# A complex feed-forward as three real products of sums and differences, in place of four

**Profiler page.** One profiled execution on the slowest core, in us unless ns is written; L12 is line 12 of the kernel. 1 busy time (PEld: TensorE's weight loads), 2 busy tenths in 40 slices (PEclk: granted clock), 3 DMA queues, 4 the chain that ended last, 5 costly groups with the idle time before them and its releaser, 6 DMA issues.

```text
span 2610.9 us, 46759 instructions; the slowest of 8 cores (2588.1 to 2610.9 us)
## 1 busy us (share of the span) xinstructions
PE 2337.4 (90%) x16408; PEld 1110.8 (43%) x16408; DVE 1229.7 (47%) x1680; ACT 1424.8 (55%) x1755; POOL 413.2 (16%) x410
## 2 busy tenths in 40 slices
PE   3759989999888998999964799999998799999997
PEld 2324434444334444444433344444433344444443
DVE  4747756666425442222324466666654544313233
ACT  5329979999942333222207399999999233322221
POOL 5038800000003331111120000000000233201111
PEclk8779989999988999999986899999999899999999
DMA  7444430003512210111134110100040312011111
GB/s 180 76 139 131 126 66 18 17 15 65 123 49 82 73 73 26 50 48 56 49 94 140 29 42 15 40 18 17 16 115 1 119 67 81 33 41 49 49 49 73
DMA packets 61743, 166.63 MB, mean 64 GB/s; under 512 B 13522, under 2 KB 29906, under 8 KB 59604
## 3 DMA queue, kind: packets, MB, share of 16 engines
q1 hardware_dynamic: 51028, 119.60, 13.4%
q0 software_dynamic: 10496, 44.05, 8.1%
HBM read 130.04 MB, written 39.85 MB: 65 GB/s over the span
## 4 chain that ended last, share of the span: by engine, by line
PE 75%; DVE 8%; POOL 4%; issue 4%; DMA 3%; ACT 3%; SPq 2%; DVEq 0%; ACTq 0%; POOLq 0%
PE ps L441 40%; PE ps L539 27%; PE ps L527 8%; DMA arena<-x 2%; PE ps L445 2%; POOL arena L389 1%; DVE bnst L773 1%; POOL arena L387 1%; SPq L197 1%; DMA arena<-bexp 1%; ACT arena L1020 1%; SPq L215 1%; DVE arena L818 1%; POOL arena L396 0%; DMA arena<-wqkv_a 0%
## 5 line engine op out<-in xcount | busy, mean ns | idle before, releaser
L441 PE MATMUL ps<-arena 128*128 128x512 bf16 (+1 forms) x5392 | 1211.0, 383 | 55.0 <-DVEq L766 15.6
L1066 ACT ACTIVATE arena<-ps 128x1024 bf16<-128x1024 f32 x1024 | 1006.4, 1026 | 193.2 <-PE ps L527 180.5
L539 PE MATMUL ps<-arena 64*128 64x512 bf16 (+1 forms) x7296 | 909.2, 359 | 30.4 <-DMA arena<-wqkv_a 12.4
L441 PEld LDWEIGHTS ps<-arena 128*128 128x128 bf16 x5392 | 498.7, 100 | 617.0 <-issue 99.5
L539 PEld LDWEIGHTS ps<-arena 64*128 64x128 bf16 x7296 | 371.8, 94 | 488.7 <-issue 387.3
L527 PE MATMUL ps<-arena 64*128 64x512 bf16 x2048 | 412.5, 384 | 46.1 <-DMA arena<-arena 25.9
L1012 ACT ACTIVATE rstd<-mv,cpool 128x1 f32<-128x1 f32 x128 | 37.4, 293 | 350.5 <-DVE mv L777 288.2
L896 DVE RECIPROCAL arena<-arena 128x512 f32<-128x512 f32 x64 | 214.6, 3353 | 7.0 <-DVE arena L891 0.5
L773 DVE BATCH_NORM_STATS2 bnst<-arena 128x6 f32<-128x512 f32 x256 | 164.6, 685 | 87.9 <-DMA arena<-x 43.4
L445 PE MATMUL ps<-identb,arena 128*128 128x128 bf16 x1024 | 87.3, 235 | 131.0 <-ACT arena L1041 89.2
L527 PEld LDWEIGHTS ps<-arena 64*128 64x128 bf16 x2048 | 121.2, 95 | 162.6 <-issue 117.3
(11 more groups left out here) (108 smaller groups left out, 1273.0 us busy)
## 6 DMA issues: line engine op xcount, KB each, us to landing
arena<-x SPq DMA_DIRECT2D x64, 512.0 KB, 4.1
arena<-arena SPq DMA_DIRECT2D x512, 32.0 KB, 1.9
xscr<-arena SPq DMA_DIRECT2D x32, 512.0 KB, 2.6
arena<-xscr SPq DMA_DIRECT2D x32, 512.0 KB, 3.2
out<-arena SPq DMA_DIRECT2D x32, 512.0 KB, 2.6
arena<-wqkv_a POOLq DMA_DIRECT2D x8, 1536.0 KB, 13.3
arena<-aexp POOLq DMA_DIRECT2D x32, 256.0 KB, 3.3
arena<-bexp POOLq DMA_DIRECT2D x32, 256.0 KB, 3.7
```

The source lines that it names most:

```text
L441: return t.matmul(out, lhsT, rhs, start=(c == 0), stop=(c == last), skip_group_check=True)
L539: i = t.matmul(banks[w], l_[hf * 64:hf * 64 + 64, :], r_[hf * 64:hf * 64 + 64, :], start=start, stop=stop, tile_position=(hf * 64, 0), ski ...
L1066: c.activation(out=bv(O_P + (k % 6) * 2048, 1024), in_=ps[:, b * 512:(b + 2) * 512], func=AF.Exp, scale=0.125).then_inc(sem["ex"], 1)
```

**Old kernel.**

| | before |
|---|---|
| device time, median of 3 runs | 2631.65 us (2614.13 to 2785.74) |
| profiled execution | 2612.53 us |
| span of its slowest core (core 6) | 2610.9 us |
| spans of its 8 cores | 2588.1 to 2610.9 us |
| mean granted TensorE clock, core 6 | 0.951 |
| TensorE matmul busy | 2337.4 us (90%) |
| VectorE busy | 1229.7 us (47%) |
| ScalarE busy | 1424.8 us (55%) |
| GpSimd busy | 413.2 us (16%) |
| chain that ended last | PE 75%, DVE 8%, POOL 4%, issue 4%, DMA 3%, ACT 3% |

**Task.**

```python
x = x + attn_a(layernorm(x))      # 16 heads, rotary
x = x + ffn(layernorm(x))
x = x + attn_b(layernorm(x))      # one head of 1024, decay mask
x = x + ffn(layernorm(x))

def ffn(x):
    W_real = unfold_tt(G1_R, G2_R)    # [512, 512]
    W_imag = unfold_tt(G1_I, G2_I)
    x_real, x_imag = split(x, 2, axis=-1)
    out_real = x_real @ W_real.T - x_imag @ W_imag.T + bias_real
    out_imag = x_real @ W_imag.T + x_imag @ W_real.T + bias_imag
    return concatenate([out_real, out_imag], axis=-1)
```

**Patch.** The feed-forward keeps three matrices of 512 x 512 in place of the 1024 x 1024 one: W_real, -(W_real + W_imag) and W_imag - W_real. With s = x_real + x_imag, TensorE computes x_imag @ -(W_real + W_imag), x_real @ (W_imag - W_real) and s @ W_real, 4 matmuls each; out_real is the third plus the first, and out_imag the third plus the second. VectorE computes s from the transposed tile and adds the products to the row in two additions: two banks at once, and then the third product to both halves. The third product has a PSUM bank of its own: bank 5 in the middle stage, where both kinds of transposes now use bank 4, and one of the two score banks in the last stage. The build on GpSimd goes over the same 32 pairs of factors in another order, and waits for the store of a bias row whose place it reuses.

```diff
-    mscr = nc.dram_tensor("mscr", [128, 8, 1024], BF16, kind="Internal").ap()
+    mscr = nc.dram_tensor("mscr", [128, 4, 1536], BF16, kind="Internal").ap()
...
-                    acc, prod = fv(O_XR + 8192, 512), fv(O_XR + 10240, 512)
+
+                    g_.wait_ge(sem["bbs"], 16)
+                    real, imag, prod = fv(O_R4 + 28672, 512), fv(O_XR + 8192, 512), fv(O_XR + 10240, 512)
                     j = 0
-                    for var in range(2):
-                        for kc in range(4):
+                    for kc in range(4):
+                        for var in range(2):
+                            acc = (real, imag)[var]
                             for c in range(4):
...
-                                        vv, kk, cc = jj // 16, jj // 4 % 4, jj % 4
+                                        kk, vv, cc = jj // 8, jj // 4 % 2, jj % 4
...
-                            b = var * 4 + kc
-                            o1, o2 = bv(O_R, 512), bv(O_R + 1024, 512)
-                            if b:
-                                g_.wait_ge(sem["ms"], 32 * b)
-                            g_.tensor_copy(out=o1, in_=acc).then_inc(sem["mo"], 1)
-                            g_.tensor_scalar(out=o2, in0=acc, scalar1=1.0 - 2.0 * var, scalar2=None, op0=ALU.mult).then_inc(sem["mo"], 1)
-                            g_.wait_ge(sem["mo"], n.up("mo", 2))
-                            at = 512 * var
-                            g_.dma_start(out=mscr[:, kc, at:at + 512], in_=o1).then_inc(sem["ms"], 16)
-                            g_.dma_start(out=mscr[:, 4 + kc, 512 - at:1024 - at], in_=o2).then_inc(sem["ms"], 16)
+                        o1, o2, o3 = bv(O_R, 512), bv(O_R + 1024, 512), bv(O_R4 + 30720, 512)
+                        if kc:
+                            g_.wait_ge(sem["ms"], 48 * kc)
+                        g_.tensor_copy(out=o1, in_=real).then_inc(sem["mo"], 1)
+                        g_.tensor_tensor(out=prod, in0=real, in1=imag, op=ALU.add).then_inc(sem["mm"], 1)
+                        g_.tensor_tensor(out=o3, in0=imag, in1=real, op=ALU.subtract).then_inc(sem["mo"], 1)
+                        g_.wait_ge(sem["mm"], n.up("mm"))
+                        g_.tensor_scalar(out=o2, in0=prod, scalar1=-1.0, scalar2=None, op0=ALU.mult).then_inc(sem["mo"], 1)
+                        g_.wait_ge(sem["mo"], n.up("mo", 3))
+                        for h, o in enumerate((o1, o2, o3)):
+                            g_.dma_start(out=mscr[:, kc, 512 * h:512 * h + 512], in_=o).then_inc(sem["ms"], 16)
...
+            def feed_forward(xa, xsum, b, b1):
+
+                for c in range(4):
+                    mm(bank(b + 1), xa(c), bv(O_M + (c * 1536 + 1024) * 2, 512), c, 3)
+                    i = mm(bank(b), xa(4 + c), bv(O_M + (c * 1536 + 512) * 2, 512), c, 3)
+                i.then_inc(sem["fh"], 1)
+                t.wait_ge(sem["xsu"], n.up("xsu"))
+                for c in range(4):
+                    i = mm(bank(b1), bv(xsum + c * 256, 128), bv(O_M + c * 3072, 512), c, 3)
+                i.then_inc(sem["fm"], 1)
...
@@ -650,6 +666,8 @@
                     if 1 <= i <= NT:
                         t.wait_ge(sem["nma"], 48 * q + 16 + i)
                         t.wait_ge(sem["tea"], 48 * q + 16 + i - 1)
+                        if i >= 3:
+                            t.wait_ge(sem["teb"], 16 * q + i - 2)
                         transposes(4, 0).then_inc(sem["tpa"], 1)
                     if i < NT:
...
                         t.wait_ge(sem["nmb"], 16 * q + i - 1)
-                        if 16 * q + i - 2:
+                        if i <= NT:
+                            t.wait_ge(sem["tea"], 48 * q + 16 + i)
+                        else:
                             t.wait_ge(sem["teb"], 16 * q + i - 2)
-                        transposes(5, 1).then_inc(sem["tpb"], 1)
+                        transposes(4, 1).then_inc(sem["tpb"], 1)
...
-                        for c in range(8):
-                            for h in range(2):
-                                m = mm(bank(2 + h), xt(c, (i - 1) * 128, 128), mat(O_M, c, h * 512, 512), c)
-                        m.then_inc(sem["fm"], 1)
+                        feed_forward(lambda c: xt(c, (i - 1) * 128, 128), O_XS + (i % 2) * 1024, 2, 5)
...
-                def tail(i):
+                def tail(i, b1):
...
-                        for c in range(8):
-                            for h in range(2):
-                                m = mm(bank(6 + h), bv(O_XT4 + (i % 2) * 2048 + c * 256, 128), mat(O_M, c, h * 512, 512), c)
-                        m.then_inc(sem["fm"], 1)
+                        if i % 4 == 3:
+
+                            t.wait_ge(sem["eb"], 64 * q + 16 * min(i // 4 + 2, 4))
+                        feed_forward(lambda c: bv(O_XT4 + (i % 2) * 2048 + c * 256, 128), O_XS + (i % 2) * 1024, 6, b1)
...
+                        if kt == 0 and s:
+                            t.wait_ge(sem["xf"], 32 * q + 16 + 4 * s - 3)
...
-                        tail(4 * s - 1)
+                        tail(4 * s - 1, u % 2)
...
-                            tail(i)
-                tail(15)
-                tail(16)
-                tail(17)
+                            tail(i, u % 2)
+                tail(15, u % 2)
+                tail(16, u % 2)
+                tail(17, u % 2)
...
+            def sum_parts(out, in0, in1):
+                v.tensor_tensor(out=out, in0=in0, in1=in1, op=ALU.add).then_inc(sem["xsu"], 1)
+
+            def add_products(x_, b, b1):
+
+                v.wait_ge(sem["fh"], n.up("fh"))
+                v.tensor_tensor(out=x_, in0=ps[:, b * 512:(b + 2) * 512], in1=x_, op=ALU.add).then_inc(sem["xh"], 1)
+                v.wait_ge(sem["fm"], n.up("fm"))
+                v.wait_ge(sem["xh"], n.up("xh"))
+                v.tensor_tensor(out=x_.rearrange("p (h c) -> p h c", h=2), in0=AP(ps, b1 * 512, [[4096, 128], [0, 2], [1, 512]]),
+                                in1=x_.rearrange("p (h c) -> p h c", h=2), op=ALU.add).then_inc(sem["xf"], 1)
...
                 for i in range(NT + 1):
+                    if i >= 1:
+
+                        v.wait_ge(sem["tea"], 48 * q + 16 + i)
+                        at = O_XT // 2 + (i - 1) * 128
+                        sum_parts(AP(ar, (O_XS + (i % 2) * 1024) // 2, [[ARENA // 2, 128], [128, 4], [1, 128]]),
+                                  AP(ar, at, [[ARENA // 2, 128], [2048, 4], [1, 128]]),
+                                  AP(ar, at + 8192, [[ARENA // 2, 128], [2048, 4], [1, 128]]))
                     if i < NT:
...
-                        v.wait_ge(sem["fm"], 32 * q + i)
                         v.wait_ge(sem["pa"], 32 * q + i)
-                        v.tensor_tensor(out=x_, in0=ps[:, 1024:2048], in1=x_, op=ALU.add).then_inc(sem["xf"], 1)
+                        add_products(x_, 2, 5)
                         v.wait_ge(sem["xf"], 32 * q + i)
                         stats(x_, 1, (i - 1) % 2)
...
+                def sum_b(i):
+                    v.wait_ge(sem["tea"], 48 * q + 32 + i + 1)
+                    o = O_XT4 + (i % 2) * 2048
+                    sum_parts(bv(O_XS + (i % 2) * 1024, 512), bv(o, 512), bv(o + 1024, 512))
+
                 def add_ffn(i):
                     x_ = fv(XSLOTB[i % 5], 1024)
-                    v.wait_ge(sem["fm"], 32 * q + 16 + i + 1)
                     v.wait_ge(sem["pa"], 32 * q + 16 + i + 1)
-                    v.tensor_tensor(out=x_, in0=ps[:, 3072:4096], in1=x_, op=ALU.add).then_inc(sem["xf"], 1)
+                    add_products(x_, 6, (q * 68 + min((i + 3) // 4, 3) * 17) % 2)
...
+                        if i >= 2:
+                            sum_b(i - 2)
...
+                sum_b(14)
                 add_ffn(13)
+                sum_b(15)
                 add_ffn(14)
                 add_ffn(15)
...
-                        turn(1, 5, i - 2)
+                        turn(1, 4, i - 2)
```

More of the change, by code:

```diff
@@ L53 @@
 O_M = O_R4 + 16384
+O_XS = O_R4 + 28672
 O_TAB = 167936
@@ L232, in sp_program @@
                 if q == 0:
-                    sy.wait_ge(sem["ms"], 16 * 16)
+                    sy.wait_ge(sem["ms"], 12 * 16)
                     sy.wait_ge(sem["bbs"], 16)
-                sy.dma_start(out=bv(O_M, 8192), in_=mscr[:, :, :]).then_inc(sem["wm"], 16)
+                sy.dma_start(out=bv(O_M, 6144), in_=mscr[:, :, :]).then_inc(sem["wm"], 16)
                 sy.dma_start(out=browf, in_=AP(bffn.tensor, 0, [[0, 128], [1, 1024]])).then_inc(sem["brow"], 16)
```

**Estimate beforehand.** TensorE was taken to bound both stages that hold the feed-forward. Last stage -25, middle stage +17 and weight build +5 summed to about -3 us: no change, 2628 us, 8 in 10 between 2596 and 2668.

**After the run.** Run time went up by 0.84%.

The changed kernel took 2646.67 us (median of 13 runs) where the kernel before took 2627.23 us (median of 13 runs in the same sessions). The ratio is 1.0084, with a 95% interval from 1.0052 to 1.0116: slower by some 22 us, by less than 2% but clear of the noise. (Executions in which one die ran at a lower clock are left out of every ratio.)

What follows compares the result with a forecast made beforehand.

Steps and rivals of the forecast that it cites:

- -25 us in the last stage: Last stage, bound by TensorE: 32 tiles save 0.86 us each, less some 3 us at the group borders, about -25 us.
- +17 us in the middle stage: Stage after the attention: three of four tiles stall; -3.4 + 5.5 us per group of four tiles, in all about +17 us.
- +5 us in the weight build: Weight build on GpSimd: the new wait for the bias store delays a load on the chain, by an estimate of 5 us.
- the links of the loop: Middle stage: second deviation about 9.8 us after the start, then two ScalarE copies, then the sum; next tile after about 12.5 us.
- The fourth round: Middle stage: three of four tiles stall, while the fourth has the query product to hide the longer loop.
- the price of the sum: VectorE's sum of two bf16 halves, estimated at 0.5 us.
- the borders of the groups: Last stage: the group borders were to take some 3 us off the saving of 32 tiles x 0.86 us.
- The strongest other way: Stalls lower TensorE's clock; 24 stalled tiles lose 3 us more each, 72 us, 2700 us; slower by over 2%: 0.15.

**Why the prediction was wrong.**

The forecast was no change (-3 us, 2628 us), from -25 us in the last stage, +17 us in the middle stage and +5 us in the weight build. Measured was a slowdown of 0.84%, about 22 us and clear of the noise: inside the range that was given, but on the other side. By the profiles the middle stages cost 46 us, the last stages with the second sequence's attention gave 10 us, and the stretch with the build gave 2 us.

**Main cause.** In the middle stage the change replaced a round paced by TensorE (11.26 us) by a longer loop through VectorE and ScalarE (12.97 us). Of this loop 1.3 us is the second addition to the row (without it a round was 1.26 us shorter), and another 1.3 us is the new sum of the two halves being held up by GpSimd: 1.76 us instead of 0.42, because it starts while GpSimd's addition of a bias row is running. With neither of the two the round was 10.39 us, the old one less its four matmuls (0.86 us); both kinds of transposes shared a PSUM bank there as well, so that bank added nothing to it. With GpSimd's addition moved behind the sum, and nothing else changed, the kernel took 2618.1 us, ratio 0.9995 to the kernel before (2616.23 us in those sessions). With ScalarE's copy of the tile moved ahead of the second deviation, so that the sum runs at once and before GpSimd's addition, it took 2595.6 us, ratio 0.989. With the middle stage as before and the rest as changed it took 2598.85 us, ratio 0.9938. That makes the cause shown: the place of the sum in the order, late and under GpSimd's addition.

**What was right: the links of the loop.** The prediction saw that TensorE would no longer pace the middle stage, that ScalarE's program order would make the sum wait for two copies, and that three of four rounds would stall. The trace showed this chain link by link. Its length of 12.5 us is close to the measured 12.97 us by two errors that nearly cancel: the second deviation came 8.8 us after the start of the round (817.70 to 826.47 on core 6) where 9.8 us were reckoned, and the sum took 1.3 us more. The fourth round, which the query products were to hide, was hidden only in part: it fell from 25.71 to 25.59 us on core 0, not by 0.86 us, and without the second addition it took 24.85 us.

**The step that failed: the price of the sum.** It was taken as 0.5 us, a figure for which no row was given, as if VectorE ran alone. Alone it takes 0.42 us, so the estimate of its own work was fair, but in 22 of the 32 rounds of every core it took 1.76 us. The +17 us for both middle stages came out as +46 us. With GpSimd's addition out of the way they were at +17.6 us (259.7 us each, against 250.6 and 251.2). That this meets the forecast so closely is luck. The steady round was then 11.65 us, not 12.5. The first rounds, the rounds with query products and the end of the stage lost more than was reckoned. And the forecast's own figures do not give 17: three stalls of 12.5 - 10.4 = 2.1 us make 6.3 us a group, not 5.5, which is +23 us for eight groups and about +3 us for the whole sum. The trace of the kernel before held the warning: GpSimd starts an addition of 2.35 us right behind each normalization, and the sum was put about 1 us behind the second one. These are GpSimd's two additions of a round before the change, and the second normalization (core 6, order of time):

```profile
875.57 2.36 POOL L417 TENSOR_TENSOR arena<-arena 128x1024 f32<-128x1024 f32 x1 [18.92 <-DVE arena L790]
...
879.04 0.81 DVE L790 TENSOR_SCALAR arena<-arena,mv,rstd 128x1024 bf16<-128x1024 f32 x1 [0.79 <-ACT rstd L1014]
880.00 2.35 POOL L421 TENSOR_TENSOR arena<-arena 128x1024 f32<-128x1024 f32 x1 [2.07 <-DVE arena L790]
```

The Trainium skill states the rule, on the page "SBUF — State Buffer", section "Who interferes with whom": a VectorE instruction with two SBUF inputs contends with a GpSimd instruction that reads SBUF, and since the shared ports are an exclusive lock, the order of issue decides which of the two blocks. The trace agrees where GpSimd came first: the sum reads two SBUF operands and ended 0.28 us after GpSimd's addition in a round on core 6, while an addition with one operand in PSUM kept its 1.23 us beside GpSimd. Where the sum came first, GpSimd's addition began 0.19 us before the sum's end by the trace and took only 0.06 us longer.

**Last stage: right mechanism, too large.** Each feed-forward inside a group did save what was forecast (0.86 us): on core 0 its tiles came every 11.21 us before and every 10.34 us after. Two rows of after, a tile apart:

```profile
1176.03 0.17 DVE L1022 RECIPROCAL recb<-ps 128x1 f32<-128x1 f32 x1 [2.62 <-PE ps L446]
...
1186.37 0.17 DVE L1022 RECIPROCAL recb<-ps 128x1 f32<-128x1 f32 x1 [2.62 <-PE ps L446]
```

But the forecast of -25 us for both sequences took 16 such savings in each and some 3 us for the borders of the groups. The second sequence's last stage fell by only 5.8 us. On core 0 ten distances between its tiles saved 0.87 us each, the first two borders 0.31 us each, and the last border lost 0.9 us (41.05 us before, 41.95 after). The borders have a new wait: the third product goes into a bank that held scores, so it waits for the last exponential of the group. In this row of after (order of time, core 6) TensorE waits for it at the last border of the first sequence; before, the feed-forward followed the transposes there without a wait:

```profile
1301.26 2.10 PE L446 MATMUL ps<-arena 128*128 128x512 bf16 x9 [1.60 <-ACT arena L1155]
```

The end of the program lost some 2.5 us: from the last tile's reciprocal to the end most cores took 26.0 us before and 28.5 us after. Two additions now stand between the feed-forwards there, so TensorE waited 2.08 us instead of 0.41 for the next to last one. It then ran it at a granted clock of 0.50, the lower level (1.2 GHz), and took 5.28 us for 12 matmuls where 16 had taken 3.61 us at 1.00. So the 5.8 us are 8.7 + 0.6 - 0.9 - 2.5, to within 0.1. Before, then after, core 1:

```profile
2585.76 3.61 PE L441 MATMUL ps<-arena 128*128 128x512 bf16 x16 [0.41 <-DVE arena L956]
...
2616.91 5.28 PE L446 MATMUL ps<-arena 128*128 128x512 bf16 x12 [2.08 <-DVE arena L821]
```

**Weight build: nothing.** The +5 us for the wait on the bias store, for which no row was given, did not come. GpSimd's first product of the build starts at 166 to 170 us in both traces, and the stretch up to the middle stage got 2.4 us shorter.

**The strongest other way** was that TensorE's clock would fall after each stall and cost 72 us more. The clock did fall: the mean granted clock of a middle stage was 0.94 after against 0.98 to 0.99 before (medians of the cores). In the steady rounds this cost nothing: three rounds in a row on core 6, at 1.00, 0.97 and 0.90, took 12.98, 12.97 and 12.98 us. At the end of the stage it did cost something. From the last tile's first addition to the first copy of the last stage (first sequence, core 0), before and after:

```profile
core 0: us, PE busy (x) PEld busy (x) DVE busy (x) ACT busy (x) POOL busy (x), PEclk, DMA share, GB/s
992.80:1033.70 40.90, 35.08 (x174) 15.84 (x171) 10.49 (x15) 13.83 (x21) 7.26 (x4) 0.96 0.10 39
...
1011.10:1056.40 45.30, 35.27 (x156) 15.36 (x153) 14.73 (x20) 12.88 (x21) 7.05 (x3) 0.85 0.09 35
```

With ScalarE's copy moved up, the two such ends of core 0 took 39.6 us at 1.00 and 43.3 us at 0.88. By these two, an estimate for the clock is 3 to 4 us at each end, and not 72 us in all. Moving GpSimd's addition alone gave back all of the measured loss, though the clock at the two ends of core 0 was 0.89 and 0.85 there, so the clock was not the main cause.

**What to carry to other kernels.**

Work taken off the engine that paces a stage is worth only the distance to the next loop, so that loop is to be added up with the new instructions in it, through every engine that it passes. An instruction added on VectorE that reads two SBUF operands has to be held against GpSimd's timetable, not only against VectorE's idle time: here 0.42 us of work took 1.76 us. And before a change is given up for a new wait, look at the program order of the engine that supplies it: one copy moved up on ScalarE turned a loss of 0.8% into a gain of 1.1%.

**What the runs showed of the hardware.**

That VectorE and GpSimd meet over SBUF was not expected where it came. The sum of 128x512 bf16 from two SBUF operands took 0.42 us alone, and 1.76 us when GpSimd's 128x1024 f32 addition had begun 0.86 us earlier. When the sum had begun 0.23 us ahead, it took 0.42 us, and GpSimd's addition 2.41 instead of 2.35 us: 0.06 us more, though the two ran together for 0.19 us. So it matters which of the two starts first. The profile shows no wait for such a hold: the instruction just looks long in the order of time, and the chain books it as "issue" (1.56 us in a round on core 6).
